# Attention steps of a two-layer kernel: the transposed scores issued ahead of the scores for the maximum

## The chip, the cores and the metric

The kernel runs on one core of a Trainium2 chip. The metric is the device time of one execution in microseconds (us). All times below are microseconds unless marked ns. PE is TensorE, PEld its weight loads, DVE is VectorE, ACT is ScalarE, POOL is GpSimd and SP is SyncE, whose queue (SPq) issues most DMAs.

## The reference

Input x is 4 x 256 x 256 (batches x tokens x features), float32. Two layers follow each other, each of them attention and then a feed-forward part, both with a residual:

```python
x = x + L0_attn(layernorm(x), ...)   # 16 query heads, 4 key groups, head size 16
x = x + L0_ffn(layernorm(x), ...)    # 8 routed experts (top 2) and 2 shared ones
x = x + L1_attn(layernorm(x), ...)   # the same attention, with an output projection
x = x + L1_ffn(layernorm(x), ...)    # one feed-forward net with 8 low-rank adapters (top 2)
...
# attention, for each batch b and head h; head h uses the keys and values of group h // 4
scores = q @ k.T * head_size ** -0.5          # 256 x 256
scores = where(causal, scores, -inf)
out = softmax(scores) @ v
```

## The kernel before

Attention is the same code for both layers, `attention(l)` with l = 0 and 1. Its work is cut into 16 steps; step n is batch n // 4 and key group n % 4, four heads with 256 queries and 256 keys. For each step the scores are computed twice.

- **A(n), the scores for the maximum** (`step_for_max(n)`, `scores_for_max`, L1352 to L1372): queries on the partitions, so that DVE can reduce over the keys (`maxima`, L845 to L859, three reductions a step, L852 once and L857 twice). A(n) is three parts, in PSUM banks 4, 5 and 6: L1363 and L1365, then L1369 and L1371 twice. A part waits for the reduction of the same part of A(n-1).
- **B(n), the transposed scores** (`scores(n, part)`, L1380 to L1402): keys on the partitions, as the product with the values wants them, with the negated maximum added by a second matmul from `NEGM`. B(n) is three parts, in banks 7, 0 and 1: L1392 and L1394 twice, then L1397 and L1400. A part waits for ACT's exponential of the same part of B(n-1), which frees the bank. The first part of a batch (n = 4b) also waits until `NEGM` of this batch has landed (L1386).
- **V(n), the product with the values** (`values(n)`, L1404 to L1418, bank 2 or 3): waits until POOL has put zeros into the causal corners of the exponentials.
- **T(n)** (`values_to_tokens(n)`, L1420 to L1427): transposes the output of two steps, after ACT has copied it (`values_out`, L593 to L598).

The maximum of a batch takes this way. When A(4b+3) is issued, PE runs **M(b)** (`transposed_max(b)`, L1374 to L1378), two transposes of the maxima into bank 4, and waits ahead of them for all three reductions of that step. ACT then writes `nmh` (`neg_max`, L571 to L576), DVE writes `nml` (`neg_low`, L861 to L866), and SP copies each into `NEGM` by a DMA (`maxima` on SP, L252 to L262). As bank 4 is free only when `nml` is written, A(4b+4) waits for `nml` (L1362).

Each engine takes its instructions in the order written. ACT's order (`softmax`, L592 to L613) in step st is: the three exponentials of B(st), each behind V(st-2); for even st from 2 on `values_out(st // 2 - 1)`, behind V(st-1); for st = 2, 6 and 10 `neg_max` of batch 1, 2 and 3. DVE's order in step st is: the reductions of A(st+5), after the last step of a batch `nml`, and for odd st from 3 on the normalising of the output that T delivered (`finish`, L868 to L882).

PE's order is written out by hand. A prologue, mixed with the projections, issues A(0) to A(4) and M(0). Then the loop over st = 0 to 16 issues A(st+5) (AHEAD is 5), M if A(st+5) was the last step of a batch (st = 2, 6, 10), B(st), T for odd st from 3 on, and V(st-1). From st = 11 on there are no more A. So A(4b+4) stands in step 4b-1, one step behind M(b) in step 4b-2.

Of the kernel before, what the change touches and what calls it, by code (L numbers as in the profile page):

```python
# [31 lines left out]
B, S, H = 4, 256, 256  # L32
# [5 lines left out]
NH, G, D = 16, 4, 16  # L38
# [36 lines left out]
def two_layers(nc, x, wqkv0, bqkv0, wqkv1, bqkv1, wo, bo, wr, w0, we, a13, w1, out):  # L75
# [5 lines left out]
    def sem(name):  # L81
        if name not in sems:
            sems[name] = ctx.enter_context(nc.semaphore(name))
        return sems[name]
# [4 lines left out]
    with ctx:  # L89
# [1169 lines left out]
        def _(pe):  # L1259
# [91 lines left out]
            def attention(l):  # L1351
# [22 lines left out]
                def transposed_max(b):  # L1374
                    pe.wait_ge(sem("max"), 48 * l + 3 * G * (b + 1))
                    for qt in range(2):
                        last = nc.tensor.transpose(PB[4][0:16, tsl(qt)], MX[:, qt, :], ident[:])
                    last.then_inc(sem("max_T"), 1)  # L1378

                def scores(st, part):  # L1380


                    b, g = st // G, st % G
                    q0 = b * S
                    if g == 0 and part == 0:
                        pe.wait_ge(sem(f"negm{b % 2}"), 64 * l + 32 * (b // 2 + 1))  # L1386
                    nm = NEGM[:, b % 2, 2 * g:2 * g + 2, :]
                    if st:
                        pe.wait_ge(sem("exp"), 48 * l + 3 * (st - 1) + part + 1)
                    bank = PB[B_BANKS[part]]  # L1390
                    if part < 2:
                        mm(bank[:], KS[:, g, part, q0:q0 + 128], QS[:, 2 * g:2 * g + 2, q0:q0 + S],  # L1392
                           start=True, stop=False)
                        mm(bank[:], ones[:, part, :], nm, start=False, stop=True).then_inc(sem("b_mm"), 1)  # L1394
                    else:
                        for s in range(2):
                            mm(bank[:, s * 256:(s + 1) * 256], KS[:, g, s, q0 + 128:q0 + S],  # L1397
                               QS[:, 2 * g:2 * g + 2, q0 + 128:q0 + S], start=(s == 0), stop=False)
                        for s in range(2):
                            last = mm(bank[:, s * 256:(s + 1) * 256], ones[:, s, :], nm[:, :, 128:256],  # L1400
                                      start=False, stop=(s == 1))
                        last.then_inc(sem("b_mm"), 1)  # L1402

                def values(st):  # L1404

                    b, g, n = st // G, st % G, st // 2
                    if g % 2 == 0 and n >= 2:

                        pe.wait_ge(sem("att"), 8 * l + n - 1)
                    pe.wait_ge(sem("zeroed"), 48 * l + 3 * st + 3)  # L1410
                    q0 = (g % 2) * S
                    for i in range(4):
                        mm(PB[2 + n % 2][32 * i:32 * i + VW, q0:q0 + S], VA[:, 2 * b, g, :], P0[:, st % 2, i % 2, i // 2, :],  # L1413
                           start=True, stop=False)
                    for i in range(4):
                        last = mm(PB[2 + n % 2][32 * i:32 * i + VW, q0 + 128:q0 + S], VA[:, 2 * b + 1, g, :],
                                  P1[:, st % 2, i % 2, i // 2, :], start=False, stop=True)
                    last.then_inc(sem("pv_mm"), 1)  # L1418

                def values_to_tokens(n):  # L1420

                    pe.wait_ge(sem("ot_in"), 8 * l + n + 1)
                    for g in range(2):
                        for qt in range(2):
                            last = nc.tensor.transpose(PB[2 + n % 2][:, qt * S + g * 128:qt * S + g * 128 + 128],
                                                       OTS[:, n % 2, g * S + qt * 128:g * S + qt * 128 + 128], ident[:])
                    last.then_inc(sem("ot_T"), 1)  # L1427
# [9 lines left out]
                def step_for_max(st):  # L1437
                    for part in range(3):
                        for_max(st, part)
# [24 lines left out]
                pe.wait_ge(sem("rep_act"), REP_ACT * (l + 1))  # L1464
                pe.wait_ge(sem("rep_dve"), REP_DVE * (l + 1))
                for st in range(B * G + 1):
                    if st + AHEAD < B * G:
                        step_for_max(st + AHEAD)
                        if (st + AHEAD) % G == G - 1:
                            transposed_max((st + AHEAD) // G)  # L1470
                    if st < B * G:
                        for part in range(3):
                            scores(st, part)
                    if st >= 3 and st % 2:
                        values_to_tokens((st - 3) // 2)
                    if st:
                        values(st - 1)
# [298 lines left out]

            pe.wait_ge(sem("ident"), 1)
            attention(0)
            to_features(1, 0)
            router(0, 0)  # L1780
            ffn0()

            routed()
            attention(1)
            for h in range(NC):
                pe.wait_ge(sem("att"), 8 * 1 + 4 * h + 4)
# [90 lines left out]
```

## Time and profile before

| | |
|---|---|
| time, median of 3 runs | 788.79 us (787.02 to 788.89) |
| time of the profiled execution | 786.21 us |
| its span, first to last instruction | 784.5 us |
| PE busy | 682.9 us, 87% of the span |
| DVE, ACT, POOL busy | 387.4, 274.4, 228.9 us |
| mean granted TensorE clock | 0.97 of full speed |
| loop over the steps, layer 0 | from 58.87 to about 122 us of the span |
| loop over the steps, layer 1 | from 463.69 to about 527 us of the span |

The profile is of one execution. Start times are microseconds from the start of the span. In the timeline an instruction's duration overlaps the next one's start on PE, so the time that a block of matmuls takes is read from start to start. Idle time ahead of an instruction stands in square brackets with the engine and instruction that ended it.

### The profile page before, as it was taken

How to read it: one execution, taken by the hardware profiler on the slowest of the kernel's cores; microseconds unless marked ns; L12 is line 12 of the kernel's file. 1: busy time of each engine (PE TensorE's matmuls, PEld its weight loads, DVE VectorE, ACT ScalarE, POOL GpSimd, SP SyncE). 2: the span in 40 equal slices, each digit the busy share in tenths (PEclk: the TensorE clock that was granted, in tenths of full speed). 3: DMA queues.
4: the chain of work that ended last, by engine and by line, in shares of the span. 5: the costliest groups of instructions: out<-in, count | busy, mean ns of one | idle time of the engine just before them, and what ended most of it. 6: DMA issues, size and time to landing. Idle time of an engine off the chain costs nothing.

```text
span 784.5 us, 10039 instructions
## 1 busy us (share of the span) xinstructions
PE 682.9 (87%) x3461; PEld 492.2 (63%) x3461; DVE 387.4 (49%) x837; ACT 274.4 (35%) x490; POOL 228.9 (29%) x246
## 2 busy tenths in 40 slices
PE   4888886899989999999937897885789999799994
PEld 3546564678856666666625555664568888578883
DVE  7545544573353333333246545528663435953444
ACT  4444453533311111111123453462543333143321
POOL 6003353037301221221242012344361332632310
PEclk9999999999999999999977999997999999999998
DMA  2000048574412212212140000004011121012100
GB/s 75 0 3 4 3 153 330 229 270 150 161 62 41 40 29 42 41 28 42 20 108 0 1 3 3 3 3 161 2 41 40 41 81 66 16 41 80 68 1 27
DMA packets 20880, 49.15 MB, mean 63 GB/s; under 512 B 2401, under 2 KB 13793, under 8 KB 20833
## 3 DMA queue, kind: packets, MB, share of 16 engines
q1 hardware_dynamic: 16752, 43.37, 16.1%
q0 software_dynamic: 4080, 5.15, 3.9%
q8 instruction: 30, 0.49, 0.3%
q14 instruction: 18, 0.14, 0.1%
HBM read 37.82 MB, written 10.43 MB: 62 GB/s over the span
## 4 chain that ended last, share of the span: by engine, by line
PE 75%; DVE 13%; ACT 5%; issue 3%; DMA 2%; POOL 1%; SPq 0%; DVEq 0%; ACTq 0%
PE PB L1270 10%; PE PB L1571 10%; PE PB L1271 10%; PE PB L1272 10%; PE PB L1621 7%; PE PB L1660 5%; PE PB L1579 2%; PE PB L1348 2%; PE PB L1413 2%; PE PB L1392 2%; PE PB L1394 2%; DVE XNP L814 2%; PE PB L1614 2%; PE PB L1369 2%; PE PB L1349 1%
## 5 line engine op out<-in xcount | busy, mean ns | idle before, releaser
L379 POOL TENSOR_TENSOR W1L<-W1R,W1H 128x1024 fp32r<-128x1024 f32 (+1 forms) x28 | 51.8, 1854 | 109.6 <-ACT W1H L517 109.6
L1571 PE MATMUL PB<-WE,XGT 128*128 x184 | 82.9, 593 | 0.5 <-DVE XGT L1076 0.5
L462 POOL DMA_INDIRECT total<-RY,out_row x23 | 36.0, 1566 | 154.3 <-DVE RY L1124 154.3
L608 ACT ACTIVATE P<-PB 128x512 f32<-128x512 f32 x96 | 50.3, 596 | 60.7 <-PE PB L1394 60.6
L409 POOL TENSOR_SCALAR_AFFINE_SELECT P<-P 128x256 f32<-128x256 f32 x64 | 28.0, 441 | 119.4 <-ACT P L608 117.2
L678 ACT ACTIVATE RHT<-PB 128x512 f32<-128x512 f32 x23 | 13.7, 597 | 140.4 <-PE PB L1614 140.4
L1621 PE MATMUL PB<-WE,RHT 128*128 x230 | 55.7, 389 | 0.8 <-ACT RHT L678 0.8
L1212 DVE TENSOR_TENSOR XM<-SK,PB 128x512 f32<-128x512 f32 x28 | 19.2, 686 | 73.8 <-PE PB L1272 42.2
L1571 PEld LDWEIGHTS PB<-WE,XGT 128*128 128x128 f32 x184 | 33.3, 190 | 33.9 <-issue 33.8
L517 ACT ACTIVATE XKh<-XK 128x512 fp32r<-128x512 f32 x42 | 26.5, 632 | 78.2 <-DVE XK L1218 77.0
L1621 PEld LDWEIGHTS PB<-WE,RHT 128*128 128x128 f32 x230 | 41.8, 190 | 12.5 <-issue 7.7
L1289 PE MATMUL PB<-ident,XNP 128*128 128x128 f32 x80 | 15.9, 366 | 35.1 <-DVE XNP L814 35.1
L857 DVE TENSOR_REDUCE MX<-PB 128x2 f32<-128x512 f32 x64 | 40.9, 682 | 0.0
L852 DVE TENSOR_REDUCE MX<-PB 128x4 f32<-128x512 f32 x32 | 22.2, 692 | 34.1 <-PE PB L1365 34.1
L1116 DVE COPY RHT<-PB 128x128 f32<-128x128 f32 x23 | 6.7, 292 | 63.5 <-PE PB L1614 63.5
L800 DVE TENSOR_TENSOR XKl<-XK,XKh 128x512 fp32r<-128x512 f32 x42 | 29.6, 708 | 14.4 <-ACT XKh L517 14.0
L1289 PEld LDWEIGHTS PB<-ident,XNP 128*128 128x128 f32 x80 | 13.0, 190 | 37.2 <-DVE XNP L814 27.2
L1348 PE MATMUL PB<-stgh,SEL 128*128 128x512 f32 x64 | 29.3, 457 | 7.6 <-ACT KS L517 2.9
L1270 PE MATMUL PB<-XKh,W1H 128*128 128x512 f32 x84 | 32.9, 392 | 1.6 <-DVE XKl L800 1.6
L1271 PE MATMUL PB<-XKh,W1L 128*128 128x512 f32 x84 | 32.7, 389 | 0.0
L1272 PE MATMUL PB<-XKl,W1H 128*128 128x512 f32 x84 | 32.7, 389 | 0.0
L379 POOL TENSOR_TENSOR WL<-WR,WH 128x768 fp32r<-128x768 f32 x10 | 18.6, 1864 | 47.6 <-ACT WH L517 47.6
(272 smaller groups left out, 1744.4 us busy)
## 6 DMA issues: line engine op xcount, KB each, us to landing
WE<-in_we SPq DMA_DIRECT2D x16, 960.0 KB
W1R<-in_w SPq DMA_DIRECT2D x14, 768.0 KB, 4.4
WR<-in_w SPq DMA_DIRECT2D x10, 384.0 KB, 3.5
slots<-empty SPq DMA_DIRECT2D x1, 2990.0 KB, 12.6
XG<-slots SPq DMA_DIRECT2D x23, 130.0 KB, 2.1
X<-in_x SPq DMA_DIRECT2D x4, 256.0 KB, 4.3
total<-X SPq DMA_DIRECT2D x1, 1024.0 KB, 4.7
X<-total SPq DMA_DIRECT2D x4, 256.0 KB, 3.7
```

What stands on the lines that cost most here:

```text
L379: g.tensor_tensor(dst, src, f32(hi), ALU.subtract).then_inc(sem(then), 1)
L462: g.indirect_dma_start(out=total0, out_offset=bass.IndirectOffsetOnAxis(ap=out_row[:, i % 4:i % 4 + 1], axis=0), in_=RY[:, i % 2, :], in_o ...
L608: a.activation(dst, src, ACT.Exp, scale=D ** -0.5).then_inc(sem("exp"), 1)
L800: v.tensor_tensor(dst, src, f32(hi), ALU.subtract).then_inc(sem(then), 1)
L857: v.tensor_reduce(mx[:, 1, :, 2 * gq + j], PB[A_BANKS[1 + j]][:].rearrange("p (h k) -> p h k", h=2), axis=AX.X, op=ALU.max).then_inc(sem(" ...
L1270: mm(out_, wh, xh, start=start, stop=False)
L1271: mm(out_, wl, xh, start=False, stop=False)
L1272: return mm(out_, wh, xl, start=False, stop=stop)
L1348: mm(bank[:], pick_high, stgh[h][:, m, :], start=True, stop=False)
L1571: last = mm(PB[3 * (j % 2) + n][:], XGT[:, j % 2, kt, :], cols_of(ev, kt * WGU + n * 512, 512), start=kt == 0, stop=kt == KT - 1)
L1621: last = mm(PB[7][:, 128:128 + H], RHT[:, i % 2, k, :], cols_of(before, KT * WGU + k * H, H), start=k == 0, stop=k == IT0 - 1)
L1660: last = mm(PB[w][:], a_, b_[:, w, 1, et, :], start=False, stop=(et == ET - 1 and b_ is MAl), skip_group_check=True)
```

## The change

In the loop over the steps, the three parts of B(st) are issued first, ahead of A(st+5) and M, and not behind them. Nothing else moves, no instruction is added or removed, and the orders of the other engines stay. The order of a step was A(st+5), M, B(st), T, V(st-1) and is now B(st), A(st+5), M, T, V(st-1). In this diff `step_for_max` is A, `transposed_max` is M and `scores` is B.

```diff
                 for st in range(B * G + 1):
+                    if st < B * G:
+                        for part in range(3):
+                            scores(st, part)
                     if st + AHEAD < B * G:
                         step_for_max(st + AHEAD)
                         if (st + AHEAD) % G == G - 1:
                             transposed_max((st + AHEAD) // G)
-                    if st < B * G:
-                        for part in range(3):
-                            scores(st, part)
                     if st >= 3 and st % 2:
                         values_to_tokens((st - 3) // 2)
                     if st:
                         values(st - 1)
```

## Rows read from the trace of the kernel before

**Rows 1.** Busy time by stage (x instructions), then PE clock, DMA share, GB/s
```profile
58.87:105.77 46.90, 40.11 (x349) 28.12 (x347) 26.04 (x47) 20.23 (x39) 15.32 (x32) 1.00 0.01 3
...
463.69:510.55 46.86, 40.06 (x348) 28.12 (x346) 25.97 (x47) 20.23 (x39) 15.96 (x32) 1.00 0.01 3
...
527.00:560.00 33.00, 21.59 (x126) 16.58 (x124) 23.81 (x81) 10.58 (x18) 9.85 (x8) 0.84 0.27 96
```

**Rows 2.** Waits of PE, 58 to 118 us: total, times, longest
```profile
PE PB L1377 <- DVE MX L857: 3.8, 3, 1.3
PE PB L1363 <- DVE nml L865: 3.0, 2, 1.5
PE PB L1392 <- DMA NEGM<-nml: 1.1, 1, 1.1
```

**Rows 3.** Timeline of PE, steps 2 to 4, 6 and 11 of layer 0
```profile
64.87 0.39 PE L1363 MATMUL PB<-causal,identb 128*128 128x512 bf16 x1
...
67.48 0.39 PE L1377 MATMUL PB<-ident,MX 128*16 128x128 f32 x2 [1.26 <-DVE MX L857]
67.62 0.48 PE L1392 MATMUL PB<-QS,KS 128*128 128x512 f32 x1
...
69.19 0.63 PE L1413 MATMUL PB<-P,VAP 128*17 128x256 f32 x8
...
71.55 0.38 PE L1363 MATMUL PB<-causal,identb 128*128 128x512 bf16 x1 [1.51 <-DVE nml L865]
...
72.63 0.48 PE L1392 MATMUL PB<-QS,KS 128*128 128x512 f32 x1
...
74.13 0.60 PE L1425 MATMUL PB<-ident,OTS 128*128 128x128 f32 x4
74.66 0.63 PE L1413 MATMUL PB<-P,VAP 128*17 128x256 f32 x8
...
75.43 0.39 PE L1363 MATMUL PB<-causal,identb 128*128 128x512 bf16 x1
...
85.38 0.39 PE L1377 MATMUL PB<-ident,MX 128*16 128x128 f32 x2 [1.26 <-DVE MX L857]
...
105.77 0.50 PE L1392 MATMUL PB<-QS,KS 128*128 128x512 f32 x1
```

**Rows 4.** Timeline of ACT, step 2 of layer 0
```profile
68.37 1.58 ACT L608 ACTIVATE P<-PB 128x512 f32<-128x512 f32 x3 [3.52 <-PE PB L1394]
70.11 0.60 ACT L598 ACTIVATE OTS<-PB 128x512 f32<-128x512 f32 x1 [0.16 <-PE PB L1416]
70.60 0.36 ACT L576 ACTIVATE nmh<-PB 16x256 fp32r<-16x256 f32 x1
```

**Rows 5.** Timeline of DVE, step 2 of layer 0
```profile
66.15 1.28 DVE L857 TENSOR_REDUCE MX<-PB 128x2 f32<-128x512 f32 x2
70.99 0.41 DVE L865 SCALAR_TENSOR_TENSOR nml<-PB,nmh 16x256 fp32r<-16x256 f32 x1 [3.56 <-ACT nmh L576]
```

**Rows 6.** Timeline of PE, step 3 of layer 1
```profile
476.39 0.38 PE L1363 MATMUL PB<-causal,identb 128*128 128x512 bf16 x1 [1.51 <-DVE nml L865]
```

**Rows 7.** Timeline of SP's queue, the DMA of batch 1, layer 0
```profile
71.53 0.50 SPq L262 DMA_DIRECT2D NEGM<-nml  x1
```

**Rows 8.** Chain that ended last, batch 3 of layer 0, then layer 1
```profile
107.33 2.40 DMA NEGM<-nml
...
512.11 2.17 DMA NEGM<-nml
```

**Rows 9.** DMA issues: engine, op, count, KB each, median us to landing
```profile
XG<-slots SPq DMA_DIRECT2D x23, 130.0 KB, 2.1
...
WR<-in_w SPq DMA_DIRECT2D x10, 384.0 KB, 3.5
...
bob<-in_bo SPq DMA_DIRECT2D x1, 128.0 KB, 4.5
```

## The prediction, made before the changed kernel ran

> **What bounds the kernel now.** I read the busy times by stage first [rows 1]. The changed code runs in two stretches, one for each layer. In 46.90 us of the first, PE is busy for 40.11, DVE for 26.04, ACT for 20.23, and the DMA engines for 0.01 of the time. So PE sets the pace here, and only what makes PE stand still can be won. The clock is at 1.00, the 2.4 GHz level, in both.
>
> The view of PE's waits says where it stands still [rows 2]: 3.8 us ahead of M (three times), 3.0 us ahead of an A that waits for `nml` (twice), and 1.1 us once ahead of B(12), which waits for the DMA of `nml`. Layer 1 has the same A wait of 1.51 us [rows 6] (twice again, steps 3 and 7), so four in all.
>
> The timelines then show what each of these waits hangs on [rows 3 to 5]. In step 2, A(7) starts at 64.87. DVE needs all its reductions, the last two of which end at 66.15 + 1.28 = 67.43, and M(1) starts at 67.48. B(2) follows at 67.62 and V(1) at 69.19. ACT's copy of the output waits for V(1) (70.11), `nmh` stands behind that copy in ACT's queue (70.60), `nml` starts at 70.99 and ends at 71.40, and A(8) starts at 71.55. The reader is to see that the A wait does not hang on M directly: M was over 4 us ahead of it. It hangs on **V(1)**, over the copy that stands in ACT's queue ahead of `nmh`. From the start of V(1) to the start of A(8) is 71.55 - 69.19 = 2.36 us, of which PE has work only for V itself.
>
> **Sizes of the blocks**, from start to start [rows 3]: A is 72.63 - 71.55 = 1.08; B is 74.13 - 72.63 = 1.50; T is 74.66 - 74.13 = 0.53; V is 75.43 - 74.66 = 0.77; M is 67.62 - 67.48 = 0.14. B ahead of V takes 69.19 - 67.62 = 1.57, so the turn from B to V costs 0.07.
>
> **The change, part by part.** It removes and adds no instruction. In each layer the 11 blocks of B in steps 0 to 10 change place (later steps have no A), and no DMA or other queue is touched. If the order is seen as one long row, A, M, B, T, V, A, M, B, T, V becomes B, A, M, T, V, B, A, M, T, V. Two things change: between M and V there is no B any more, and between V and the next A there is one.
>
> *The wait ahead of M stays.* In both orders M stands right behind A(4b+3), and DVE starts its reductions when the first part of that A is done. Nothing fills the 1.26 us, three times in a layer.
>
> *Up to M(1).* B(2) now stands ahead of A(7), so A(7) starts one B later, at 64.87 + 1.50 = 66.37, and M(1) at 67.48 + 1.50 = 68.98.
>
> *From M(1) to A(8).* V(1) comes right behind M(1), at 68.98 + 0.14 = 69.12, or at 69.19 if the turn to V costs its 0.07 here too. Before, it was at 69.19. ACT has long done the exponentials of B(2) (they start 0.75 after B and take 1.58 [rows 3, 4]; B(2) now starts at 64.87), so the chain from V(1) to A(8) takes its 2.36 us as before, and A(8) again starts at 71.48 to 71.55. But within the 2.36 us PE now runs V, 0.77, and B(3), 1.50, which together are 2.27. A wait of 0.09 is left of it. B(3) needs the banks that the exponentials of B(2) freed, at about 64.87 + 0.75 + 1.58 = 67.20, and it starts at 69.9, so it does not wait.
>
> *Behind A(8).* A(8), T and V(2) take 1.08 + 0.53 + 0.77 = 2.38, so step 4 begins at 73.93, where before it began at 75.43. This is the gain: 1.50 us, one B, which had stood behind A(8) and now lies in the wait. As step 4 begins with B(4), A(9) comes at the same time as before, and M(2) near 85.38 too. V(5) then comes a B earlier than before, and the second A wait (step 7) is filled in the same way. In step 10 M(3) is followed by V(9) directly, 3.0 us earlier than before. From V(9) on the order of both kernels is the same, and so is the 1.1 us wait of B(12), as its chain also starts at V(9).
>
> *The DMA of `nml`, the one cover that becomes thin.* B(4) needs `NEGM`, whose second DMA goes out at 71.53 [rows 7]. Its landing time is seen only where PE waits for it: 2.40 us after its issue in layer 0 and 2.17 in layer 1 [rows 8]. That gives 73.93 in layer 0, and with the 0.04 that PE took to start, 73.97. B(4) now wants to start at 73.93; before, A(9) lay ahead of it. So it is late by 0.04 in layer 0 and by nothing in layer 1. B(8) is the same case. I take 0.04 twice, 0.1 in all. Bounds from the nearest rows: 2.1 us (a 130 KB load in a quiet stretch) makes it nothing; 3.5 us (loads of 384 KB, median) makes B(4) late by 1.14 and four such by 4.6 [rows 9]. I stay with the rows of the same transfer, as this is the same 16 KB in a stretch where the DMA engines have 0.01 of work.
>
> The Trainium skill bears on this transfer ("DMA: Bandwidth & Descriptors", Anatomy of one DMA and Latency and other measured facts): it gives about 2.0 us fixed, and says that memory latency dominates it, 0.2 us on average and 2 us at high load. An estimate from that page is 2.04 us for 16 KB when quiet, under the trace's 2.17 to 2.40, and the sum would stay at 5.9 or 6.0 won; at high load it would be some 3.8 us, each of the four B would be 1.4 or 1.5 late, and nothing would be left. The trace shows no such load here.
>
> *Turns.* In steps without T, V now follows A or M where it followed B. The trace does not show that turn; between 0 and the 0.07 of the turn from B. If it costs nothing, three such places in a layer give 0.2 more each layer, and the first steps somewhat more. B behind V is in the trace at 105.77, at the end of the stretch [rows 3], with 0.50 for its first matmul where 0.48 stands behind A: nothing. B(3) beside ACT's copy and DVE's `nml` writes other banks than they read, so I take nothing for it.
>
> **The sum.** 2 waits x 2 layers x 1.50 = 6.0, less 0.1 for the DMA: 5.9 us. Counted from the waits it is 4 x (1.51 - 0.09) = 5.7, the lower bound without an effect of the DMA; with no cost of turns it is 6.4. The profiled execution took 786.21 (its span is 784.5), so it would become 780.3. The median of the runs shown is 788.79, 2.6 above the profiled execution; against it, the changed kernel should have 782.9. What follows attention starts from its last output, and its loads are issued behind attention in SP's queue, so I see nothing with a time of its own that would take the gain back.
>
> **The rivals.**
> 1. *The DMA of `nml` takes the place of the wait.* For it: the cover is 0.04 short by the longer landing, and four B wait for it. Against it: both landings seen, 2.40 and 2.17. Each 0.1 more costs 0.4 in all. With 3.5 us, 4.6 are lost of 6.0, and the time is 788.79 - 1.4 = 787.4, no change.
> 2. *The same, beyond the point where it decides.* From a landing of 2.40 + 1.50 = 3.9 us on the kernel is slower. With the 4.5 us of the `bob` load [rows 9], each B is 2.1 late, 8.6 in all: 788.79 + 2.6 = 791.4. Against it: those loads are larger and come from device memory.
> 3. *The change does nothing*, because B(3) can't run in the wait, or the wait moves whole. It would need ACT or the chain from V(1) to be late by 1.5. For it: ACT's queue holds `values_out`, `nmh` and the exponentials in one order. Against it: by the sums above each of them has its input in time. 788.8.
> 4. *The clock takes some of it back.* Behind the attention of layer 1 the clock has a mean of 0.84 from 527 to 560 [rows 1], between the 1.2 and 2.4 GHz levels, with PE busy for 21.59 of 33.00. As the layers' later parts start 3 and 6 us earlier, the stretches at 1.2 GHz can fall otherwise over the work. At 1.2 GHz work takes twice its time, so 3 us of it more or less move the time by 3: 779.9 to 785.9. The Trainium skill ("TensorE: Matmul & The Clock Gate", Part 1) says that activity releases the throttle; fewer idle gaps in attention then speak for no loss within it.
>
> **How the numbers follow.** The forecast (both waits filled in both layers, 5.9 won) has 0.78, rival 4 with a loss 0.06, rival 1 0.07, rival 3 0.05, rival 2 0.04. About 0.3% (2.4 us) is what a measurement of this kernel can tell from no change. Faster are the forecast and most of rival 4, and a little of rival 1 with a short delay: 0.87. Rivals 1 and 3 give the same: 0.09. Slower: 0.04. The forecast's own range is 5.5 to 6.4 won, and with the spread of the runs before (787.02 to 788.89) 780.6 to 783.4; with the clock and with a DMA late by some tenths it reaches 786.0. The range is 780.5 to 786.0, which leaves rivals 1 to 3 out.
>
> **What the profile of the changed kernel would show.** PE's A waits for `nml` fall from 1.51 to about 0.1 in steps 3 and 7 of both layers; a B stands right behind V ahead of them. The three waits ahead of M stay at 1.26. B(12) still waits about 1.1 and 0.9. B(4) and B(8) follow V with a wait of at most 0.1; a wait there of 1 us for the DMA is rival 1. From the first B of a layer's loop to its last V the time is 3.0 us less; if that holds but the total is not 5.9 less, the clock behind attention is the place to look. A wait of B(3) for an exponential would be rival 3.

## The result, and the profile after

The changed kernel takes 779.9 us (median of 8 runs, 779.02 to 784.46), the kernel before 786.83 us in runs beside it (median of 8, 786.14 to 791.81). The ratio is 0.9911, with a 95% interval of 0.9885 to 0.9937: 6.9 us less, clear of the noise. The forecast was 782.9 with a range of 780.5 to 786.0, so the time lies 0.6 under the range. The profiled execution took 779.75, with a span of 778.0 and a mean clock of 0.974; the one before had 784.5 and 0.970. The spans differ by 6.5.

To see where the 6.5 went, each profile is cut at the same events: the first matmul of each attention loop, the first transpose (L1289) behind it, and the matmul that counts the experts' choices (L1527).

| stretch | before | after | difference |
|---|---|---|---|
| start to first matmul of loop 0 | 58.87 | 59.07 | +0.20 |
| loop 0, to the first transpose behind it | 63.60 | 61.67 | -1.93 |
| from there to the count | 30.68 | 29.58 | -1.10 |
| to the first matmul of loop 1 | 310.54 | 308.53 | -2.01 |
| loop 1, to the first transpose behind it | 63.33 | 61.43 | -1.90 |
| rest | 257.48 | 257.72 | +0.24 |

The changed loops give 3.8 us, not 5.9. A further 2.7 net (3.1 in two stretches, less 0.4 in the others) comes from stretches whose code is the same in both.

First the loop. PE's waits in the profile after, layer 0 and then layer 1 (total, times, longest); they answer to [rows 2]:

```profile
PE PB L1377 <- DVE MX L857: 3.8, 3, 1.3
PE PB L1392 <- DMA NEGM<-nml: 1.1, 1, 1.1
...
PE PB L1392 <- DMA NEGM<-nml: 0.9, 1, 0.9
```

The wait of A for `nml` is gone from the list, twice in each layer. The waits ahead of M and of B(12) have the size they had. The timeline of PE in layer 0, from the loop's start to step 4 and then M(2), answers to [rows 3]:

```profile
59.07 0.58 PE L1392 MATMUL PB<-QS,KS 128*128 128x512 f32 x1
59.49 0.40 PE L1394 MATMUL PB<-NEGM,ones 128*128 128x512 f32 x1
...
61.73 0.28 PE L1371 MATMUL PB<-causal,identb 128*128 128x256 bf16 x1
61.77 0.48 PE L1392 MATMUL PB<-QS,KS 128*128 128x512 f32 x1
62.09 0.39 PE L1394 MATMUL PB<-NEGM,ones 128*128 128x512 f32 x1
...
69.39 0.39 PE L1377 MATMUL PB<-ident,MX 128*16 128x128 f32 x2 [1.26 <-DVE MX L857]
69.71 0.63 PE L1413 MATMUL PB<-P,VAP 128*17 128x256 f32 x8
...
70.48 0.50 PE L1392 MATMUL PB<-QS,KS 128*128 128x512 f32 x1
70.82 0.39 PE L1394 MATMUL PB<-NEGM,ones 128*128 128x512 f32 x1
...
72.06 0.38 PE L1363 MATMUL PB<-causal,identb 128*128 128x512 bf16 x1
...
73.22 0.60 PE L1425 MATMUL PB<-ident,OTS 128*128 128x128 f32 x4
73.75 0.63 PE L1413 MATMUL PB<-P,VAP 128*17 128x256 f32 x8
...
74.53 0.50 PE L1392 MATMUL PB<-QS,KS 128*128 128x512 f32 x1
...
86.17 0.39 PE L1377 MATMUL PB<-ident,MX 128*16 128x128 f32 x2 [1.26 <-DVE MX L857]
```

B(3) at 70.48 lies between V(1) at 69.71 and A(8) at 72.06. V to A is 2.35 us, as before (2.36), with a B in it. ACT and DVE run the chain as forecast, which answers to [rows 4, 5]: V(1) ends, the copy follows at once, and A(8) starts 0.14 behind `nml`.

```profile
66.05 1.58 ACT L608 ACTIVATE P<-PB 128x512 f32<-128x512 f32 x3 [1.97 <-PE PB L1394]
70.62 0.60 ACT L598 ACTIVATE OTS<-PB 128x512 f32<-128x512 f32 x1 [2.99 <-PE PB L1416]
71.11 0.36 ACT L576 ACTIVATE nmh<-PB 16x256 fp32r<-16x256 f32 x1
```
```profile
71.51 0.41 DVE L865 SCALAR_TENSOR_TENSOR nml<-PB,nmh 16x256 fp32r<-16x256 f32 x1 [2.17 <-ACT nmh L576]
```

But M(1) comes 69.39 - 59.07 = 10.32 behind the loop's start, where before it was 67.48 - 58.87 = 8.61. That is 1.71 later, not 1.50. And from M(1) to M(2) it is 86.17 - 69.39 = 16.78, where before it was 17.90: 1.12 less, not 1.50. Something costs about 0.1 in every step, and the experiments look for it.

Then the stretches outside. The granted clock (third number from the end) from 125 to 130 us, before and after:

```profile
125.00:130.00 5.00, 3.82 (x11) 2.02 (x12) 3.48 (x13) 0.00 (x0) 2.78 (x3) 0.66 0.99 413
```
```profile
125.00:130.00 5.00, 4.84 (x25) 3.29 (x23) 2.38 (x10) 0.36 (x1) 1.27 (x2) 1.00 1.02 429
```

Before, part of the router's matmuls ran at the 1.2 GHz level there; after, none did. This is the 1.1 us of the third line of the table. The 2.0 of the fourth line lie in part ahead of loop 1, where layer 1's projection starts, again before and after:

```profile
415.00:420.00 5.00, 3.02 (x11) 2.76 (x12) 4.20 (x8) 1.68 (x3) 1.13 (x1) 0.50 0.00 0
```
```profile
415.00:420.00 5.00, 5.00 (x22) 4.14 (x21) 2.98 (x5) 2.42 (x4) 0.00 (x0) 0.84 0.00 0
```

The first ten matmuls of that projection all ran at the 1.2 GHz level before (from 418.60, each about 0.43 behind the one ahead) and only the first three after (from 415.31, the later ones 0.23 apart). That is some 1.4 of the 2.0. Whether the gain outside the loops belongs to the change is the second question for the experiments.

### The profile page after: what moved, and what is told of

Read it like the earlier page. It is cut to its first block, busy times and chain, and to the rows that moved or that the text cites. A ratio compares the mean times of both kernels' runs of the same rounds, so it can differ in the third digit from the quotient of the medians.

```text
span 778.0 us, 10023 instructions
## 1 busy us (share of the span) xinstructions
PE 682.2 (88%) x3445; PEld 491.6 (63%) x3461; DVE 386.1 (50%) x837; ACT 273.7 (35%) x490; POOL 228.1 (29%) x246
## 4 chain that ended last, share of the span: by engine, by line
PE 75%; DVE 13%; ACT 5%; DMA 3%; issue 2%; POOL 1%; SPq 0%; DVEq 0%; ACTq 0%
PE PB L1571 10%; PE PB L1270 10%; PE PB L1271 9%; PE PB L1272 9%; PE PB L1621 7%; PE PB L1660 5%; PE PB L1348 2%; PE PB L1579 2%; PE PB L1392 2%; PE PB L1413 2%; DVE XNP L814 2%; PE PB L1394 2%; PE PB L1369 2%; PE PB L1614 2%; PE PB L1365 1%
## 5 line engine op out<-in xcount | busy, mean ns | idle before, releaser
L1289 PE MATMUL PB<-ident,XNP 128*128 128x128 f32 x80 | 16.0, 367 | 35.1 <-DVE XNP L814 35.1
L800 DVE TENSOR_TENSOR XKl<-XK,XKh 128x512 fp32r<-128x512 f32 x42 | 29.6, 707 | 14.4 <-ACT XKh L517 14.0
L1289 PEld LDWEIGHTS PB<-ident,XNP 128*128 128x128 f32 x80 | 12.9, 190 | 37.5 <-DVE XNP L814 27.2
```

Of the source, the lines that this page charges most:

```text
L800: v.tensor_tensor(dst, src, f32(hi), ALU.subtract).then_inc(sem(then), 1)
```

## The experiments

The runs of an experiment are compared with runs of the kernel before beside them, whose medians were 786.59 (e0, e1, e2 and e4), 786.23 (e5 to e8) and 786.53 (e9, e10). "Loops" are the two loop lengths, cut as in the table above; "outside" is the span less both; "clock" is the mean of the profiled execution.

| kernel | median us | ratio (95%) | loops | outside | clock |
|---|---|---|---|---|---|
| before | 786.83 | | 63.60, 63.33 | 657.6 | 0.970 |
| changed | 779.9 | 0.9911 (0.9885 to 0.9937) | 61.67, 61.43 | 654.9 | 0.974 |
| e0 before again | 786.92 | 1.0001 (0.9983 to 1.0019) | 63.57, 63.37 | 659.3 | 0.972 |
| e1 two steps | 782.26 | 0.9942 (0.9925 to 0.996) | 60.78, 60.57 | 659.0 | 0.968 |
| e2 other steps | 792.43 | 1.0072 (1.0057 to 1.0086) | 65.88, 65.78 | 659.7 | 0.962 |
| e4 all waits filled | 771.66 | 0.981 (0.9795 to 0.9826) | 55.93, 55.67 | 659.4 | 0.967 |
| e5 causal last | 787.77 | 1.0016 (0.9997 to 1.0035) | 64.62, 64.39 | 658.1 | 0.970 |
| e6 changed again | 782.26 | 0.9944 (0.9923 to 0.9965) | 61.67, 61.46 | 657.4 | 0.968 |
| e7 before, shorter warming | 783.51 | 0.9964 (0.9951 to 0.9977) | 63.54, 63.33 | 652.5 | 0.976 |
| e8 changed, longer warming | 786.47 | 1.0001 (0.9987 to 1.0014) | 61.70, 61.46 | 661.5 | 0.966 |
| e9 filled, moved late | 777.55 (one) | | 55.92, 55.68 | 664.2 | 0.968 |
| e10 filled, shorter warming | 766.65 | 0.9757 (0.9731 to 0.9783) | 55.95, 55.72 | 651.7 | 0.971 |

### The change in two steps only (e1)

```diff
                 for st in range(B * G + 1):
+                    first = st in (G - 1, 2 * G - 1)
+                    if st < B * G and first:
+                        for part in range(3):
+                            scores(st, part)
                     if st + AHEAD < B * G:
...
-                    if st < B * G:
+                    if st < B * G and not first:
```

> B stands ahead of A only in steps 3 and 7, where A waits for nml; every other step has the order of before. Theory: what the change wins is one B in each of the four A waits, 1.5 each, and what it loses is a turn of 0.10 in each step in which B follows V and A is followed by V or T (0.34 from the first to the second matmul of B behind V). This kernel has the turn in 4 steps only, not in 22. So each attention loop should be 2.8 to 2.9 us shorter than before, where the whole change made it 1.7 to 1.9 shorter, and the total should be 5.6 less than before by attention alone, 2 less than the changed kernel. Rival: the missing 1.1 of each loop is not turns but the wait itself, only partly filled; then each loop is 1.8 shorter here too, and the kernel has the time of the changed one.

Measured: the loops are 2.82 and 2.76 shorter than before, and 0.89 and 0.86 shorter than in the changed kernel. PE's timeline in steps 2 and 3 of layer 0:

```profile
67.49 0.39 PE L1377 MATMUL PB<-ident,MX 128*16 128x128 f32 x2 [1.26 <-DVE MX L857]
67.63 0.48 PE L1392 MATMUL PB<-QS,KS 128*128 128x512 f32 x1
...
69.19 0.63 PE L1413 MATMUL PB<-P,VAP 128*17 128x256 f32 x8
...
69.96 0.51 PE L1392 MATMUL PB<-QS,KS 128*128 128x512 f32 x1
...
71.54 0.38 PE L1363 MATMUL PB<-causal,identb 128*128 128x512 bf16 x1
...
72.70 0.60 PE L1425 MATMUL PB<-ident,OTS 128*128 128x128 f32 x4
73.23 0.63 PE L1413 MATMUL PB<-P,VAP 128*17 128x256 f32 x8
...
74.01 0.39 PE L1363 MATMUL PB<-causal,identb 128*128 128x512 bf16 x1
```

M(1) and V(1) stand where they stood before, to 0.01 us, and step 4 begins at 74.01, 1.42 earlier than the 75.43 of [rows 3]. Twice that is the 2.8 of the loop. So a filled wait is worth 1.42 where the sum of the forecast had 1.50, and most of the loss, 0.9 in each loop, lies in the nine other steps. The total is 782.26, 4.3 less than before, where the loops alone give 5.6; the outside took 1.4 more than in the profile before, although its code is the same.

### The other steps only (e2)

```diff
+                    first = st not in (G - 1, 2 * G - 1)
```

The rest of the edit is that of e1.

> The other half of the change: B ahead of A in every step but 3 and 7, which keep the order of before, so that both A waits for nml stay. Theory of the turns: each loop becomes about 1 us longer than before (9 steps with a turn of 0.10 to 0.11, and 0.2 for the first B behind the warming matmuls), the total about 2 us longer, if the clock is the same. Rival (the order costs nothing by itself): the time of before.

Measured: 2.3 and 2.4 longer, not 1. The sign is right and the size is not. The timeline and the windows show what came on top:

```profile
69.63 0.63 PE L1413 MATMUL PB<-P,VAP 128*17 128x256 f32 x8
...
71.99 0.59 PE L1363 MATMUL PB<-causal,identb 128*128 128x512 bf16 x1 [1.51 <-DVE nml L865]
72.01 0.99 PE L1365 MATMUL PB<-KS,QS 128*128 128x256 f32 x2
...
73.98 0.78 PE L1392 MATMUL PB<-QS,KS 128*128 128x512 f32 x1
...
75.96 0.60 PE L1425 MATMUL PB<-ident,OTS 128*128 128x128 f32 x4
```
```profile
72.00:75.00 3.00, 3.00 (x10) 2.10 (x11) 1.96 (x3) 0.00 (x0) 0.00 (x0) 0.50 0.04 11
...
92.00:95.00 3.00, 3.00 (x26) 2.26 (x28) 2.12 (x4) 1.57 (x3) 0.82 (x2) 1.00 0.04 11
```

Here the two waits of PE, 1.26 ahead of M and 1.51 ahead of A, lie close together, with only M and V between them. Behind the first such pair the clock was granted at 0.50, and A(8) and B(3) together take 75.96 - 71.99 = 3.97 us, where [rows 3] have 74.13 - 71.55 = 2.58. Behind the second pair of the same loop (A(12) at 91.58) it stayed at 1.00. In layer 1 the window of 481 to 484 us has 0.54. So 1.4 of the 2.3 are the clock, and 0.9 are left for the turns, 0.10 for each of the nine steps. That the closeness of the waits brought the clock down is an inference from this one kernel; no run moves them apart again. The median clock of the six executions, 0.962, is under that of every other kernel of the table.

### All of the waits filled (e4)

```diff
+                    first = st in (G - 1, 2 * G - 1)
+                    if st < B * G and first:
+                        for part in range(3):
+                            scores(st, part)
                     if st + AHEAD < B * G:
                         step_for_max(st + AHEAD)
-                        if (st + AHEAD) % G == G - 1:
-                            transposed_max((st + AHEAD) // G)
-                    if st < B * G:
+                    if st < B * G and not first:
...
                     if st:
                         values(st - 1)
+                    if st + AHEAD < B * G and (st + AHEAD) % G == G - 1:
+                        transposed_max((st + AHEAD) // G)
```

> The order of before with three moves: B ahead of A in steps 3 and 7, and M behind V in steps 2, 6 and 10, so that B and V (1.57 and 0.77) lie between A(4b+3) and M. If the 1.26 ahead of M is only DVE's three reductions running alone, this fills it three times in a layer, and as V is ahead of M, nmh and nml no longer wait for a late V. Each loop then becomes 7 us shorter than before: 2 x (1.5 + 1.5) and 1.5 for the third M, less 0.2 to 0.5 for turns and for the DMA of batch 3. Total 13 to 14 us less than before. Rival: nmh comes later, as it stands behind the exponentials of B in ACT's queue, and the A waits for nml return with some 1 us each; then 9 to 10 less.

Measured: 7.67 and 7.66 less in the loops, 14.9 less in all. The two longest waits of PE left in the loop of layer 1, and steps 2 and 3 of layer 0:

```profile
PE PB L1392 <- DMA NEGM<-nml: 0.8, 1, 0.8
PE PB L1425 <- ACT OTS L598: 0.7, 1, 0.7
...
```
```profile
66.24 0.48 PE L1392 MATMUL PB<-QS,KS 128*128 128x512 f32 x1
...
67.80 0.63 PE L1413 MATMUL PB<-P,VAP 128*17 128x256 f32 x8
...
68.58 0.39 PE L1377 MATMUL PB<-ident,MX 128*16 128x128 f32 x2
68.72 0.48 PE L1392 MATMUL PB<-QS,KS 128*128 128x512 f32 x1
...
70.21 0.39 PE L1363 MATMUL PB<-causal,identb 128*128 128x512 bf16 x1
```

B(2) and V(1) cover DVE's reductions, and B(3) covers `nmh` and `nml`; neither M nor A waits. The rival, a return of the A waits, did not come. The loops won 0.7 more than expected. A listed wait starts only when the last matmul ends; read from start to start, M stood 1.54 behind A's last matmul before the change (65.94 to 67.48), where the list has 1.26.

### An A that begins with an fp32 matmul (e5)

```diff
-                        mm(bank[:], identb[:], causal[:]..., start=True, stop=False)
                         for j in range(2):
-                            last = mm(..., QS[:, 2 * g + j, q0:q0 + 128], KS..., start=False, stop=(j == 1))
+                            mm(..., QS[:, 2 * g + j, q0:q0 + 128], KS..., start=(j == 0), stop=False)
+                        mm(bank[:], identb[:], causal[:]..., start=False, stop=True).then_inc(sem("a_mm"), 1)
```

> The kernel before, with the first part of each A turned: its two fp32 products first and the bf16 product that adds the causal mask last, so that A too begins with an fp32 matmul. Theory: a B behind V costs 0.10 more than an A behind V because V's end leaves the fp32 weight load of B's first matmul uncovered (0.34 from its start to the next matmul), where A begins with a bf16 matmul whose load takes 0.10 and under which the next load lies. Then every A that follows V without a wait (7 in each layer) costs 0.10 more here, 0.7 a loop, 1.4 in all. Rival: the turn belongs to B's place in the order, not to its first load; then the loops take what they took before, 63.6 and 63.3.

Measured: 1.05 and 1.02 more than e0 in the loops, where 0.7 was expected for the seven A behind V without a wait. The rest is in A that the expectation left out: the first one, behind the warming matmuls, takes 1.29 (60.25 to 61.54) instead of 1.09, and the two behind the wait for `nml` take 1.17 instead of 1.08. The A behind a B takes 1.10 in both kernels. The timeline of one A behind V (L1364 and L1366 are here what L1365 and L1363 are in the other kernels):

```profile
80.73 0.50 PE L1364 MATMUL PB<-KS,QS 128*128 128x256 f32 x2
81.08 0.39 PE L1366 MATMUL PB<-causal,identb 128*128 128x512 bf16 x1
81.11 0.59 PE L1369 MATMUL PB<-KS,QS 128*128 128x512 f32 x1
...
81.94 0.48 PE L1392 MATMUL PB<-QS,KS 128*128 128x512 f32 x1
```

This A takes 81.94 - 80.73 = 1.21, with the same matmuls that take 1.10 in the kernel before. Its two fp32 products together take 0.35 until the next matmul starts, where in e5 the same two take 0.24 behind a B (63.01 to 63.25); B's first takes 0.34 behind V (70.82 - 70.48). The whole of e5 is 0.16% slower than before, with an interval that touches 1, so this is shown by the profile and not by the total.

### The clock and the position in time (e0, e6, e7, e8, e9)

e0 and e6 are the two kernels unchanged. e7 and e8 have `keep_warm(1)` and `keep_warm(19)` for `keep_warm(10)`. e9 is e4 with `keep_warm(10 if l else 33)`.

> The kernel before, unchanged, to see its clock and its time by stage in another execution. Theory A: the 3.1 us that the changed kernel won between the two attentions are the clock's: the stretches at 1.2 GHz fall otherwise from one execution to the next, and the time goes up by 0.8 us for each 0.001 that the mean clock is lower. Then this trace need not have the low clock at 125 to 130 us. Theory B: they belong to the order of the kernel, and this trace repeats it.

> The changed kernel once more, unchanged. Theory A (the position of the work in time sets which stretches run at 1.2 GHz, and does so alike in most executions): the time outside the two attention loops is again some 3 us under that of the kernel before, and the total 779 to 781. Theory B (chance of the one execution, or of the chip in that hour): the time outside the loops is as before, 598 to 600, and the total about 782.8, which is 786.6 less the 3.8 of the loops.

> The kernel before with 1 warming matmul instead of 10 ahead of each attention loop, which moves all that follows 1.9 us earlier in each layer, as the change does, with the loops themselves in the order of before. Theory A (position in time): outside the loops and the warming it wins the same 2 to 3 us as the changed kernel, so that the total is 6 to 7 less than before. Theory B: it wins only what is left out, 3.9 us at most, and less if the loop has to wait for its last inputs.

> The changed kernel with 19 warming matmuls instead of 10 ahead of each loop, 1.9 us more in each layer, so that all behind the loops stands where it stood in the kernel before. Theory A: it loses the 3 us outside the loops again and takes about the time of the kernel before, 786 to 787. Theory B: it takes 3.9 us more than the changed kernel, about 784.

> The kernel with all waits filled, with 33 warming matmuls instead of 10 ahead of the loop of layer 0, 5.0 us more, so that the transposes behind this loop start near 120.0 us and not at 115.05. In ten profiles the stretch from them to the count of the choices took 29.6 us where they started from 119.6 to 121.7, and 30.7 to 30.9 where they started at 115.05 or from 122.5 on. Theory A (which part of this stretch runs at 1.2 GHz follows from its position in time): 29.6 here. Theory B (it follows from the kernel's loop or from chance): 30.7 as in the same kernel unmoved.

Measured: e0 has the low clock in the same place (0.57 from 127 to 131 us) and 30.74 us up to the count. e6 has 29.59 there, as the changed kernel had, but in the later stretches it took 2.98 more (310.14 + 259.09 against 308.53 + 257.72), and its median is 782.26 with runs from 779.65 to 784.71. So the changed kernel itself has times of 779 to 785, and of the gain outside its loops only 0.2 (to the first profile of the kernel before) to 1.9 (to e0) is left in the second profile. e8 is 4.2 above e6, close to the 3.9 that was added. e7 has won 2.7 at the median; a wait of 0.5 for ACT came up ahead of each loop's first A, so the warming gives 2.9 of its 3.9:

```profile
PE PB L1363 <- ACT VAP L564: 0.5, 1, 0.5
```

These runs do not all speak for one theory. e7 is for theory B, as A wanted 6 to 7 less in all. e6's median is near B's 782.8, but four of its nine executions took 781 or less, as theory A has it. e8's 786.47 is the number that theory A named (786 to 787); B had about 784, which fits only if e6, beside it, is taken as the base. The single executions say more than the medians. The 75 executions of the kernel before in all sets have a lowest time of 785.14; less the 3.8 of the loops that is 781.3, and nine of the 17 executions of the changed kernel lie under it. These nine are at 780.8 or less. Of e8's twelve, with the 3.9 taken off, only the lowest lies under it, at 781.1. So in about half of its executions the changed kernel wins more than its loops give, beyond anything that the kernel before shows, and with the warming made 3.9 longer this is nearly gone.

The stretch up to the count was in two classes, 29.6 and 30.7 to 30.9, in ten profiles, and there the class followed the position. e9 was made to break this. Its first transpose starts at 120.71, as the changed kernel's does at 120.74:

```profile
120.71 1.04 PE L1289 MATMUL PB<-ident,XNP 128*128 128x128 f32 x8
```
```profile
124.00:128.00 4.00, 3.40 (x9) 1.83 (x10) 2.48 (x11) 0.00 (x0) 2.21 (x3) 0.60 1.01 422
```

It has the low clock and takes 30.91. Theory A falls for this stretch: the same position gives both classes. e10, whose stretch starts at 113.31, has 29.6, where e4 has 30.7 from 115.05.

### The fastest version (e10)

This is e4 with a shorter warming ahead of each loop:

```diff
-                keep_warm(10)
+                keep_warm(1)
```

> The kernel with all waits filled, with 1 warming matmul instead of 10 ahead of each loop. In the kernel before, the same cut won 2.7 us of the 3.9 that it leaves out, as a wait of 0.5 for ACT's last copy of V came up in each layer. Here the same: 769 us, 2 to 3 less than with 10. Rival: the clock falls behind the shorter warming and gives it back; then 771 to 772.

Measured: 766.65, 2.4% less than before, 5.0 less than e4. The loops are e4's. The expectation of 769 was too cautious: in this profile the outside is 7.7 less than in e4's, of which the left out warming can explain 3.9 at most; the rest is of the size of the spread of the outside, and no run separates it.

## Why the prediction was right and wrong, point by point

The direction and the filled wait were right, the time was outside the range. The difference from 782.9 to 779.9 has three terms: -2.0, +2.1 and -3.1, of which the last is what the first two leave. The first two cancel by luck: with them alone the time would be 783.0 and in the range. Two steps failed: the cost of the turns between blocks, which the sum took as nothing and which measured 2.1; and the clock's share outside the loops, for which the sum had nothing and the range too little.

- **The base, -2.0.** The forecast was set against the median of three runs, 788.79. Eight runs have 786.83, and the three later sets 786.23 to 786.59. The profiled execution's 786.21, which the sum was first made against, was the better base; I chose the other.
- **The filled wait: right.** V(1) to A(8) stayed at 2.36 (2.35), the wait of A fell from 1.51 to nothing that the list shows (A(8) starts 0.32 behind B's last product, at 71.74, where 0.24 is usual, so 0.08 is left and 0.09 was forecast), B(3) did not wait for an exponential, and e1 gives 1.4 for each.
- **The turns, +2.1: the step of the sum that failed.** "B behind V is in the trace at 105.77 ... with 0.50 for its first matmul where 0.48 stands behind A: nothing." The two durations are of no use here, because the B behind A starts while A's last matmul still runs: at 61.77, 0.04 behind the start of that matmul (L1371 at 61.73, 0.28 long). Read from start to start, B's first matmul takes 0.34 behind V, where the same kind takes 0.23 within B (71.05 to 71.28), and the A that it replaced there lost nothing at this place. The block sizes hide the same thing. A's 1.08 ends where B starts, under A's last matmul; ahead of T the same A takes 73.22 - 72.06 = 1.16. The prediction had the sign of this: 1.50 a wait by the blocks, but 1.51 - 0.09 = 1.42 by the waits. It took the 0.08 between them as a range, and e1 measured the 1.42. The turn to V was more than the 0 to 0.07 too: M takes 0.32 to the start of V (69.39 to 69.71) and 0.14 to that of B. Each step with the new order takes about 0.1 more (M(1) to M(2) is 16.78, where 17.90 - 1.50 = 16.40 was forecast), and the first B behind the warming matmuls has 0.42 to its second. e1, with the new order in two steps, is 0.9 shorter in each loop than the changed kernel; e2, with it in the nine others, is 0.9 longer by the turns. So of the 2.1, 0.3 lie in the four filled waits and 1.8 in the other eighteen steps. e5 shows what it hangs on: an A that begins with an fp32 matmul pays it too, so it is not B's place in the order.
- **The waits ahead of M: right**, 1.26 three times. e4 shows in addition that other work can lie in them.
- **The DMA of `nml` (rivals 1 and 2): right that it is no cost.** It landed 2.38 us after its issue for batch 3 of layer 0. For batch 1 the DMA of `nml` went out at 72.04, and B(4) at 74.53 stands 0.33 behind V's last product, as every B behind V does. The turns made its cover longer, so the 0.1 us that I took for it was not paid. The figure of the Trainium skill that the prediction sets beside it ("DMA: Bandwidth & Descriptors", Anatomy of one DMA) is a fit for DMAs issued from gpsimd; this one goes out from SP's queue, so their nearness tests neither.

```profile
105.62 2.38 DMA NEGM<-nml
```

- **The clock (rival 4), -3.1: the step that took the time out of the range.** "I see nothing with a time of its own that would take the gain back" looked for a loss only. The rival was given 779.9 to 785.9 and the forecast's range was cut at 780.5, so its faster side was left out. The profiles show the low clock in fewer matmuls at 125 and at 415 us, which accounts for 1.1 and some 1.4. In the runs it is in part the spread of a kernel's own executions: the outside differs by 2.5 in two profiles of the same changed kernel (654.9 and 657.4), and by 1.7 in two of the kernel before. The time won outside in the first measurement (3.1) was not repeated in full in the second; over all 17 executions the changed kernel has a median of 780.8. That is 5.5 to 6.1 less than before, of which the loops give 3.8.
- **Rival 3** (the change does nothing) did not occur.

What stays open: by what way the change wins about 2 us outside its loops in the median. That it does so in half of its executions is in the counts above, and the mean clock is 0.974 in 5 of its 17 executions, but at most 0.972 in all 12 of e0 and the 55 of the kernel before beside the experiments. The position in time was excluded as the cause for one stretch only (e9), and e8 speaks in part for it in the total. What sets the class of an execution was not found.

The Trainium skill bears on the turn ("TensorE: Matmul & The Clock Gate", Part 2, Step-by-step): TensorE loads the next tile's weights while the present matmul runs. The weight loads of the changed kernel agree inside B, where each starts under the matmul ahead of it, and do not at its head: behind V the load starts together with its matmul, 0.21 after the last load of V.

```profile
74.53 0.19 PEld L1392 LDWEIGHTS PB<-QS,KS 128*128 128x128 f32 x1 [0.21 <-issue]
74.53 0.50 PE L1392 MATMUL PB<-QS,KS 128*128 128x512 f32 x1
74.64 0.19 PEld L1394 LDWEIGHTS PB<-NEGM,ones 128*128 128x128 f32 x1
```
```profile
78.87 0.10 PEld L1363 LDWEIGHTS PB<-causal,identb 128*128 128x128 bf16 x1 [0.21 <-issue]
78.88 0.42 PEld L1365 LDWEIGHTS PB<-KS,QS 128*128 128x128 f32 x2
```

The second pair is an A behind V in the kernel before. Its load too comes 0.21 after the last one of V, but the load of the bf16 tile takes 0.10, not 0.19, and the fp32 loads of L1365 start 0.01 behind it, under the bf16 matmul. That this uncovered load is the whole of the 0.1 is the reading that e5 supports; no run takes the load away alone.

## What to carry to other kernels

Move a block into a wait only in the steps that have the wait: here that is two steps of the eleven that the change touched, and the same move in nine others gave back a third of the gain. When the order of blocks changes on TensorE, price the joints from start to start, with the neighbours that they will have, and not from durations. And look at what stands between a wait and its release in the other engines' queues: putting M behind V as well filled the waits that this change left, and was worth 4.9 a loop (e4 against e1), more than the change.

## What was not expected of the hardware

- Two waits of PE of 1.26 and 1.51 us with 1.2 of work between them were followed by a clock of 0.50 for 3 us once in each loop, and by 1.00 behind the next such pair of the same loop (e2). That cost 1.4 beyond the turns: work that lies between two waits can be worth more than its own time.
- The turn of about 0.1 us at an fp32 matmul with 128 columns of weights behind matmuls with 17, against nothing seen where a bf16 matmul stands first (e5). In e5 it also came behind the warming matmuls (0.20) and behind a wait (0.09).
- Executions of one kernel differ by over 5 us (779.02 to 784.71, with a mean clock of 0.963 to 0.974), though its attention loops repeat to 0.03 us.
